# First attention: where position rows, staged values and the second half of the key and query projection are issued within a step

**Trace summary.** One profiled execution on the slowest core, in us unless ns is written; L12 is line 12 of the kernel. 1 busy time (PEld: TensorE's weight loads), 2 busy tenths in 40 slices (PEclk: granted clock), 3 DMA queues, 4 the chain that ended last, 5 costly groups with the idle time before them and its releaser, 6 DMA issues.

```text
span 1852.2 us, 29762 instructions
## 1 busy us (share of the span) xinstructions
PE 1642.5 (89%) x9136; PEld 1099.2 (59%) x9137; DVE 1007.7 (54%) x2099; ACT 748.5 (40%) x1616; POOL 605.3 (33%) x632
## 2 busy tenths in 40 slices
PE   4888779778888999956999998999899999799996
PEld 3444445444546766733676766666576677577664
DVE  5654355446555633375666665666466666455334
ACT  4033224333342233314655564556455556222331
POOL 4001110111000167407544454445345451003772
PEclk9699899899988999977999999999899999889998
DMA  5123212312306123430221011111110111251335
GB/s 134 31 49 61 47 30 48 63 31 38 55 25 215 36 92 99 117 117 1 37 16 18 13 38 12 17 15 35 13 19 13 37 15 13 73 169 42 98 97 174
DMA packets 94295, 104.24 MB, mean 56 GB/s; under 512 B 53086, under 2 KB 80352, under 8 KB 92864
## 3 DMA queue, kind: packets, MB, share of 16 engines
q1 hardware_dynamic: 82912, 72.31, 18.2%
q0 software_dynamic: 11264, 30.43, 6.2%
HBM read 66.64 MB, written 19.01 MB: 46 GB/s over the span
## 4 chain that ended last, share of the span: by engine, by line
PE 58%; DMA 16%; DVE 12%; issue 6%; SPq 4%; POOL 3%; ACT 1%; DVEq 0%; POOLq 0%; ACTq 0%
PE PS L1616 10%; DMA rows<-rc 10%; PE PS L1652 7%; PE PS L1823 5%; PE PS L1572 4%; PE PS L1412 4%; PE PS L1559 4%; PE PS L1786 3%; DVE MXP L972 3%; PE PS L1432 3%; PE PS L1448 3%; DMA NB<-rows 3%; PE PS L1549 2%; DMA QS<-mh 2%; PE PS L1639 2%
## 5 line engine op out<-in xcount | busy, mean ns | idle before, releaser
L1270 DVE TENSOR_REDUCE mneg<-PS 128x1 f32<-128x128 f32 (+7 forms) x256 | 193.1, 755 | 229.6 <-PE PS L1826 227.0
L697 ACT ACTIVATE PT<-PS 128x1024 f32<-128x1024 f32 (+1 forms) x192 | 153.2, 811 | 268.9 <-PE PS L1436 169.5
L845 ACT ACTIVATE P<-PS,mneg 128x128 f32<-128x128 f32 (+7 forms) x256 | 189.9, 742 | 143.9 <-DVE mneg L1270 141.6
L1823 PE MATMUL PS<-KK,QH 128*128 128x512 f32 (+3 forms) x768 | 223.8, 400 | 20.4 <-issue 12.9
L972 DVE TENSOR_REDUCE MXP<-PS 128x4 f32<-128x512 f32 x288 | 189.4, 687 | 54.2 <-PE PS L1414 52.2
L1412 PE MATMUL PS<-KS,QS 128*128 128x512 f32 (+3 forms) x384 | 158.9, 470 | 38.2 <-DVE MXP L972 17.9
L583 POOL DMA_INDIRECT xs<-xrows,src_row x96 | 93.1, 970 | 293.7 <-DVE wS L1213 261.9
L1559 PE MATMUL PS<-ident,P 128*128 128x128 f32 x1152 | 179.1, 280 | 10.4 <-ACT P L845 7.2
L1823 PEld LDWEIGHTS PS<-KK,QH 128*128 128x128 f32 x768 | 128.2, 191 | 74.6 <-issue 56.5
L754 ACT ACTIVATE sg<-PS 128x176 f32<-128x176 f32 x160 | 50.8, 318 | 297.9 <-PE PS L1616 297.9
L1432 PE MATMUL PS<-QS,KS 128*128 128x512 f32 (+2 forms) x384 | 122.9, 410 | 41.6 <-DMA QS<-mh 41.6
(11 more groups left out here) (176 smaller groups left out, 2971.5 us busy)
## 6 DMA issues: line engine op xcount, KB each, us to landing
W<-in_w_dram SPq DMA_DIRECT2D x6, 2816.0 KB
QS<-QK SPq DMA_DIRECT2D x128, 64.0 KB, 2.4
KS<-QK SPq DMA_DIRECT2D x128, 64.0 KB, 2.3
yg<-yrows SPq DMA_DIRECT2D x32, 256.0 KB, 4.3
NB<-rows SPq DMA_DIRECT2D x128, 64.0 KB, 3.6
xrows<-XN SPq DMA_DIRECT2D x2, 2048.0 KB, 34.7
QS<-in_c_rows_dram POOLq DMA_DIRECT2D x32, 80.0 KB, 2.5
KS<-in_c_rows_dram POOLq DMA_DIRECT2D x32, 80.0 KB, 7.0
```

The source lines that it names most:

```text
L697: nc.scalar.activation(PT[:, s % 4, :, lo:QC], PS[:, 2 * (s % 2):2 * (s % 2) + 2, lo:QC], ACT.Exp, scale=0.25).then_inc(a0["probs"], 1)
L845: nc.scalar.activation(P1[:, s % 4, 0:unit_width(s)], scored, ACT.Exp, bias=mneg1[:, s % 4:s % 4 + 1], accum_out=sum1[:, j % 2, 2 * h + i: ...
L1270: nc.vector.reduce_max(mneg1[:, s % 4:s % 4 + 1], scored, AXX, negate=True).then_inc(a1["maxed"], 1)
L1823: nc.tensor.matmul(PS[:, bank, at:at + width], q[:, p, h, queries], k[:, b, k0:k0 + width], start=start, stop=(q is QL and bank != parts[- ...
```

**Old kernel.**

| what | value |
|---|---|
| median of 3 runs | 1857.24 us (1855.85 to 1857.38) |
| profiled execution | 1853.89 us, its span 1852.2 us |
| granted TensorE clock, mean | 0.94 |
| TensorE busy | 1642.5 us, 89% of the span |
| VectorE, ScalarE, GpSimd busy | 54%, 40%, 33% |
| chain that ended last | PE 58%, DMA 16%, DVE 12% |
| first attention, steps 1 to 6 | about 146 to 517 us of the span |
| position copies | 64 issues of 80 KB, SyncE copies 256 of 64 KB |

**Task.**

```python
def heads(y): return y.reshape(B, S, H, hd).transpose(0, 2, 1, 3)   # B, S, H, hd = 2, 1024, 16, 16
q, k, v = heads(x @ wq + bq), heads(x @ wk + bk), heads(x @ wv + bv)
scores = jnp.einsum('bhqd,bhkd->bhqk', q, k) / jnp.sqrt(jnp.float32(hd))
rel = pos[None, :] - pos[:, None]
scores = scores + slopes[:, None, None] * rel + jnp.where(rel > 0, -jnp.inf, 0.0)
attn = softmax(scores)
out = einsum('bhqk,bhkd->bhqd', attn, v).transpose(0, 2, 1, 3).reshape(B, S, D)
return out @ wo + bo
```

**Modification.** P1 moves from slot 1 to slot 0. GpSimd waits for the first two scores of the next step instead of for the last values of the step before, and issues the position copies after the first of the eight copies of values instead of after all of them.

```diff
-        X_AT = {-1: "P0", 1: "P1", 3: "S1", 5: "B1", 7: "W1a", 9: "W1b", 13: "S0", 15: "B0", 17: "W0a", 19: "W0b"}
+        X_AT = {-1: "P0", 0: "P1", 3: "S1", 5: "B1", 7: "W1a", 9: "W1b", 13: "S0", 15: "B0", 17: "W0a", 19: "W0b"}
...
-            def stage(n, g, b):
+            def stage(n, g, b, par=None):
 
                 for kt in range(TB):
+                    if kt == 1 and par is not None:
+                        positions(g, par)
                     src = V[...]
                     last = nc.gpsimd.tensor_copy(VS[:, b, kt, :, 0:16], src.rearrange("p (h d) -> p h d", h=4))
                 last.then_inc(a0["staged"], 1)
...
             with pool.Fori(0, 3) as k:
                 g = pool.snap(k + 1)
 
-                pool.wait_ge(a0["pv"], 24 * (2 * k + 1))
+                pool.wait_ge(a0["scores"], 24 * (2 * k + 1) + 2)
                 pool.wait_ge(pool_ready, 2)
-                stage(2 * k + 2, g, 0)
-                positions(g, 0)
-                pool.wait_ge(a0["pv"], 24 * (2 * k + 2))
+                stage(2 * k + 2, g, 0, 0)
+                pool.wait_ge(a0["scores"], 24 * (2 * k + 2) + 2)
                 pool.wait_ge(pool_ready, 2)
-                stage(2 * k + 3, g, 1)
-                positions(g, 1)
+                stage(2 * k + 3, g, 1, 1)
```

**Effect.** The kernel now needs 1.8% more time.

| | before | after |
|---|---|---|
| median | 1856.55 us (4 runs, 1852.96 to 1857.38) | 1889.66 us (4 runs, 1885.33 to 1894.51) |
| ratio, 95% interval | | 1.0183 [1.0149, 1.0217] |
| profiled execution, its span | 1853.89 us, 1852.2 us | 1886.18 us, 1884.5 us |
| granted TensorE clock, mean | 0.94 | 0.937 |

The account below looks back on a forecast made before the run. TensorE was taken to set the pace, standing still at step borders until the maxima are copied: 1857.2 - 26.5 (border waits) - 4 (clock) + 7 (shared transfer engines) = 1833.7 us, predicted as 1834 us, range 1821 to 1849 us.

Parts of the forecast that it names:

- the border wait is contention with the positions, and goes: At six step borders, TensorE's wait for the maxima's transfer was put down to position copies alongside; moving them saves 26.5 us.
- shorter stops cost less clock, 4 us: At the six borders, a shorter TensorE stop would slow the clock less for the projection behind it, saving 4 us.
- P1 a slot sooner starts the copies of the first head sooner: In each step, P1 sooner would start the first head's query and key copies about a slot's scores earlier.
- I estimate a net loss of 1.2 us a step, 7 us in all: Inside the steps, the first head's copies share transfer engines with the moved positions; net of their earlier start, 7 us lost.
- The way to the other side: First head's copies stretched 4.7 us a step, position rows landing behind: 28 us back, about 1859 us; no separate chance given.
- the 4.7 us that the maxima had lost: At a border, the maxima's transfer took 7.06 us beside position copies against 2.33 without, taken as the first head's stretch.
- The chance of 0.03 for slower: For the whole kernel: slower 0.03, within 0.2% 0.05, faster by over 0.2% 0.92.

**Why the prediction was wrong.**

The main cause of the loss: the position copies of a step (eight copies into QS and KS, the stacked queries and keys) write five partitions each, keep only about five of the sixteen transfer engines busy (27.4% of sixteen when alone), and need about 12 us there, an estimate from eight rows of 16 KB at 1.5 us. At the border they had a lead over the copies of the first head's queries and keys, 11.5 us in the first step of the loop. Moved into the step, they start together with these copies, and the matmuls of the row maxima wait for both. In the first step of the loop the position rows were complete at 165.6 us instead of 157.6 and the head's copies at 165.9 instead of 160.4. TensorE waited 79.2 us here over six steps instead of 11.6. With positions and staged values moved, and the second half of the projection (P1) left in its slot, the kernel was already slower by 1.0175 [1.0112, 1.0238], the whole change by 1.0183. With position rows of 5 KB instead of 16, on the same five partitions, the wait was 2.9 us.

Both ends of this wait come late, for the same backlog. The position rows took 15.2 to 17.8 us from first issue to last landing before, the head's copies 6.8 to 7.9. Started together, the positions alone would hold the maxima back by an estimated 8 to 11 of the 13 us, even if they slowed no other copy. The head's copies were slowed too: with the move alone 40 of the 128 counts of a head's eight copies came late, the share of five engines in sixteen.

- That the border wait is contention with the positions, and goes: right. Waits of 41.6 us fell to 12.6, 29.0 us less where 26.5 were forecast; the transfer of the maxima took 2.19 us instead of 7.06.
- That shorter stops cost less clock, 4 us: right in sign. The projection behind the stop (P1, at the second border) took 1.94 us instead of 3.73, and TensorE was busy 7.5 us less in five steps. But the mean granted clock of that stretch did not rise, 0.90 against 0.92: in the new stop, from 150.1 to 165.9 us, it was 0.74.
- That P1 a slot sooner starts the copies of the first head sooner: right by itself. With P1 alone in slot 0 the ratio was 0.9955 [0.9919, 0.9991] and the waits of the maxima were 3.6 us, on another chip, instead of 11.6. Beside the moved positions it was worth nothing, 342.2 us for five steps with it and without it.
- "I estimate a net loss of 1.2 us a step, 7 us in all" for sharing the transfer engines with the positions: this is the step that failed. It measured 67.6 us. The 7 us came without a working, and the sum had no term for the time that the positions themselves need: the maxima wait for them too, and only the lead at the border had hidden it. Spread over all sixteen engines, the 40 rows of a step would be an estimate of 3.8 us at 1.5 us a row. With as many bytes on sixteen partitions, in rows of 5 KB, the wait was 22.4 us, 10.8 more than before, which is near the 7 us; on five partitions in rows of 16 KB it is 79.2.
- The way to the other side was named, with the right place, the copies of the first head, but sized by the 4.7 us that the maxima had lost. It also had the position rows land behind these copies; they landed 0.3 to 1 us ahead of them. The transfer of the maxima is two small copies, issued before the positions or among the first of them, so it met the first part of the backlog. The head's eight copies met all of it, 13 us more on the chain. Six times 13 is 78 us, of which the copies' earlier start and the former waits take some; 67.6 us came out as waiting. The chance of 0.03 for slower was far too low for a mechanism that had been named.

The sum with measured terms: 67.6 of new waits, less 29.0 at the borders, less 7.5 of busy time (read over five of the steps), gives 31 us, against 32.3 us between the spans.

What the trace before had already shown: position copies issued from 141.04 to 145.5 us still held 27.4% of the sixteen engines in the stretch from 146 to 152 us, and the last landed at 157.6 us, the head's last copy at 160.4. At the border most of this tail lay in a gap of the transfer queues; the border wait was the price of a place where the rest was nearly free.

The Trainium skill, on its page "DMA: Bandwidth & Descriptors", section "Why a DMA increments its semaphore by 16 and not by 1", says that a copy runs on the largest number of engines, up to sixteen, that divides the slowest dimension of both its sides, and that some copies issued by GpSimd are given sixteen engines with ⌈partitions/16⌉ partitions on each. By either rule the data of five partitions go to five engines; the trace agrees, with 4.4 engines' worth for five partitions alone. The section also tells of engines taken in turn by a cursor, for copies from GpSimd on fewer than sixteen. In that case an engine would get two or three rows of a step, an estimate of 3.8 us at 1.5 us a row. The delay of 13 us and the 40 late counts of 128 speak against it here.

What stays open: the records do not name the engine of a packet, so that the same five engines carry all eight copies is concluded from the share, the delay and the late counts. How the engines take turns between the two queues was not tried, and no run parts the two waits, for the positions and for the head's copies. In the kernels with shortened rows (5 KB) part of the computation is left out. The one with five partitions and such rows and the one with sixteen long rows are single executions.

**What to carry to other kernels.**

Before a transfer is moved, work out how long its busiest engine needs, from its share of the engines and its rows in the trace, not from its bytes over all engines. Then look at two things at the new place: when its own data are needed, and what else is issued in that time. A transfer of few partitions with long rows is a long backlog on a few engines, and a copy spread over all of them is complete only when the slowest one is. A wait removed at one border is only a gain if the neighbour that caused it does not meet a larger and more urgent batch.

**What the runs showed of the hardware.**

- Position copies of 16 partitions with rows of 5 KB, instead of 5 partitions with rows of 16 KB and as many bytes, took 57 us of waiting away (79.2 to 22.4 us over six steps). Sixteen partitions with rows of 16 KB, 3.2 times the bytes, added only 19 us (98.3).
- Copies of five partitions all went to the same five engines, as far as counts tell: 40 of the 128 counts of eight copies over sixteen partitions came late beside them, in each of six steps.
- With both waits short, the granted clock was near its full value: with five partitions and rows of 5 KB the five steps ran at 0.99 and TensorE was busy 240.0 us for the same instructions, against 254.9 us at 0.92 before. Of the 38.9 us by which these steps were shorter, 14.9 are busy time and the rest waits. This is one execution, on another chip.
- Transfers from the SyncE queue to QS, issued between those to KS, seem to land in 3.4 us while those to KS take 11.1 us (152 to 158 us after the change). A head's copies share one semaphore, and landings are read from it in order of issue, so the last counts, which come from the slow engines, are put down to the later copies. The two figures do not say that a copy to QS was faster.
